# Expert tiles of 256 slots over batches of spans, with rows looked up in a table

## What was changed

Spans are taken in batches of 3, 3 and 2. A batch has one region of rows per expert, in which the expert's tokens of all its spans stand one behind another, and is worked in tiles of 256 slots: 31, 31 and 23 tiles, 85 in all, one every 8 steps. As a tile's row is not known when the program is built, VectorE writes it to a table, and SyncE reads it into a register before the load of the tokens and before the store of the results. The biases of the up products lie behind the weights as columns of float32 and are applied by ScalarE's activation and VectorE's product. The results' rows are zeroed too, the gathers of results are placed two steps apart, and 56 steps lie between the spans of a batch.

```diff
+BIG = 2 * P
+WROW = 3 * DFF + 2 * NC4
+BATCHES = ((0, 1, 2), (3, 4, 5), (6, 7))
+TILES_OF = [2 * B * P // BIG * len(v) + E - 1 for v in BATCHES]
+CAP = [B * P // BIG * len(v) for v in BATCHES]
+ROWS_OF = [BIG * (E * c + E - 1) for c in CAP]
+STRIDE = 8
...
+SPREAD = 56
...
+def batch_of(p):
+    return [z for z, spans in enumerate(BATCHES) if p in spans][0]
+def tile_of(i):
+    z = max(z for z in range(len(BATCHES)) if FIRST[z] <= i)
+    return z, i - FIRST[z]
...
 # TensorE
+            def up(i, n, ch):
+                o = (bA, bB)[n][ch // 2][:, BIG * (ch % 2):BIG * (ch % 2) + BIG]
...
-                    e.matmul(o[:, f], m.bst[:, n, f], onehot, start=True, stop=False)
-                    e.matmul(o[:, f], W[:, 2 * n, f], x[:, 0:P], start=False, stop=False)
-                    e.matmul(o[:, f], W[:, 2 * n, f], x[:, P:2 * P], start=False, stop=False)
-                    last = e.matmul(o[:, f], W[:, 2 * n + 1, f], x[:, 0:P], start=False, stop=True)
+                e.matmul(o, W[:, 2 * n, f], x[:, 0:BIG], start=True, stop=False)
+                e.matmul(o, W[:, 2 * n, f], x[:, BIG:2 * BIG], start=False, stop=False)
+                last = e.matmul(o, W[:, 2 * n + 1, f], x[:, 0:BIG], start=False, stop=True)
...
+                elif k in (14, 15):
+                    half_ = k - 14
+                    if half_ == 0:
+                        e.wait_ge(s_hl, 2 * i + 2)
+                        wait(e, s_ye, i)
+                        e.wait_ge(s_xe, min(i + 3, TILES))
...
 # ScalarE
-                    e.activation(sa, bA, ACT.Silu).then_inc(s_sa, 1)
+                    ins = e.activation(sa[:, ch, :], bA[h][:, BIG * (ch % 2):BIG * (ch % 2) + BIG], ACT.Silu,
+                                       bias=wt[i % 5][:, 3 * DFF + ch:3 * DFF + ch + 1])
...
 # GpSimd
-                if k < 2 * B:
-                    b, v = divmod(k, 2)
+                if k < 4 * B and k % 2 == 0:
+                    b, v = divmod(k // 2, 2)
                     if k == 0:
+                        done = FIRST[batch_of(p)] + TILES_OF[batch_of(p)]
                         for n in range(2):
-                            e.wait_ge(s_res[n], 16 * len(range(n, NT * (p + 1), 2)))
-                        wait(e, s_yd, 4 * p)
+                            e.wait_ge(s_res[n], 16 * len(range(n, done, 2)))
+                        wait(e, s_yd, 4 * (p - 1))
...
-                if k == -14:
+                if k == -16:
...
-                    wait(e, s_dn, i - 5)
+                    wait(e, s_dn, i - 4)
...
 # VectorE
-                    e.tensor_tensor(hb, bB, sa, ALU.mult).then_inc(s_hb, 1)
+                    ins = e.scalar_tensor_tensor(hb[:, ch, :], bB[h][:, BIG * (ch % 2):BIG * (ch % 2) + BIG],
+                                                 wt[i % 5][:, 3 * DFF + NC4 + ch:3 * DFF + NC4 + ch + 1], sa[:, ch, :], ALU.add, ALU.mult)
...
 # SyncE
+            def rows(i):
+                z, at = tile_of(i)
+                at_row = e.value_load(tab[0:1, i:i + 1], min_val=0, max_val=ROWS_OF[z] - BIG)
+                return z, bass.ds(at_row, BIG)
...
+                    z, mine = rows(i)
+                    wait(e, s_xt, i - 2)
+                    e.dma_start(xt[i % 3].rearrange("p (t c) -> p t c", t=2),
+                                m.xs[z][mine, :].rearrange("(t p) c -> p t c", t=2)).then_inc(s_xl[i % 3], 16)
+                elif k == 19:
+                    z, mine = rows(i)
+                    if i == 0:
+                        e.wait_ge(s_yz, 16 * len(BATCHES))
                     e.wait_ge(s_ye, i + 1)
...
+            def zero(n):
+                if n == 0:
                     e.wait_ge(s_z, 1)
...
+                area = m.xs[n].bitcast(F32) if n < len(BATCHES) else m.ys[n - len(BATCHES)]
+                cols = area.shape[0] * area.shape[1] // P
+                run = cols // (area.shape[0] // BIG)
+                e.dma_start(area.rearrange("(p i) c -> p (i c)", p=P).rearrange("p (n c) -> p n c", c=run),
+                            zeros[:, 0:run].rearrange("p (o c) -> p o c", o=1).broadcast_to([P, cols // run, run])).then_inc(s_xz[n] if n < len(BATCHES) else s_yz, 16)
...
-                if r == 0 and s % 16 == 0:
-                    zero(s // 16)
+                if (G + 60) % 100 == 0 and 0 <= (G + 60) // 100 < 2 * len(BATCHES):
+                    zero((G + 60) // 100)
```

More of the change, by code:

```diff
@@ L108, in lay_out @@
     m.iota8 = sb("iota8", [P, E])
[L109 removed]
+    m.iotaT = sb("iotaT", [P, max(TILES_OF)])
     m.pcol = sb("pcol", [P, 1])
@@ L114, in lay_out @@
     m.onesb = sb("onesb", [P, P], BF16)
-    m.bst = sb("bst", [P, 2, DFF], F16)
+    m.b12 = sb("b12", [P, E, 2 * NC4])
     m.b3s = sb("b3s", [P, D], F16)
-    m.wd = nc.dram_tensor("wd", [E * P, 6 * DFF], F16).ap()
-    m.xs = [nc.dram_tensor(f"xs{j}", [SLOTS, 2 * D], F16).ap() for j in range(NJ)]
-    m.ys = [nc.dram_tensor(f"ys{j}", [SLOTS, D], F32).ap() for j in range(NJ)]
+    m.wd = nc.dram_tensor("wd", [E * P, WROW], F32).ap()
+    m.xs = [nc.dram_tensor(f"xs{n}", [rows, 2 * D], F16).ap() for n, rows in enumerate(ROWS_OF)]
+    m.ys = [nc.dram_tensor(f"ys{n}", [rows, D], F32).ap() for n, rows in enumerate(ROWS_OF)]
     m.routp = sb("routp", [P, D])
@@ L213, in _ @@
                         allow_small_or_imprecise_dtypes=True))
-            step(e.iota(m.iotaT[:, :], pattern=[[1, NT]], base=0, channel_multiplier=0,
+            step(e.iota(m.iotaT[:, :], pattern=[[1, max(TILES_OF)]], base=0, channel_multiplier=0,
                         allow_small_or_imprecise_dtypes=True))
@@ L289, in _ @@
                 step(e.tensor_scalar(m.ecol[rows, :], m.pcol[rows, :], -float(WIN * n), None, ALU.add))
-            step(e.memset(m.bst[:, :, :], 0.0))
             step(e.memset(m.b3s[:, :], 0.0))
-            for kept, raw in ((m.bst[:, :, :], m.b12r), (m.b3s[:, :], m.b3r)):
+            for kept, raw in ((m.b3s[:, :], m.b3r),):
                 step(e.tensor_copy(kept[0:E], raw[0:E]))
@@ L300, in _ @@
             step(e.tensor_copy(m.w5T[:, 0:4, :].rearrange("p n d -> p (n d)"), m.ps[0][:, :]))
+            step(e.tensor_copy(m.b12[:, :, :].rearrange("p e n -> p n e"), m.ps[1][:, 256:256 + 2 * NC4 * E].rearrange("p (n e) -> p n e", e=E)))
             step(e.tensor_copy(m.w5T[:, 4:6, :].rearrange("p n d -> p (n d)"), m.ps[1][:, 0:256]))
@@ L311, in _ @@
                 src = m.raw5[:, n, :] if n < 5 else m.wq[:, :]
-                last = e.transpose(m.ps[n // 4][:, D * (n % 4):D * (n % 4) + D], src, m.ident[:, :])
+                e.transpose(m.ps[n // 4][:, D * (n % 4):D * (n % 4) + D], src, m.ident[:, :])
+            for n in range(2):
+                for j in range(NC4):
+                    last = e.transpose(m.ps[1][:, 256 + E * (NC4 * n + j):256 + E * (NC4 * n + j + 1)],
+                                       m.b12r[0:E, n, P * j:P * (j + 1)], m.ident[0:E, 0:E])
             last.then_inc(s_pe, 1)
@@ L359 @@
 TS0 = 868
-TILES = NJ * NT
+TILES = sum(TILES_OF)
+FIRST = [sum(TILES_OF[:z]) for z in range(len(BATCHES))]
+SPREAD = 56
 BUSY = 860
-GE = TS0 + STRIDE * TILES + 60
+GE = TS0 + STRIDE * TILES + 220
 FFN_LINKS = 9
@@ L387, in firsts_at @@
     return [(j, G - F0 - P * j) for j in range(NJ) if -15 <= G - F0 - P * j <= -3]
+def batch_of(p):
[3 more added lines that the diff above has]
+    return z, i - FIRST[z]
 def tiles_at(G):
-    return [(g, G - TS0 - STRIDE * g) for g in range(TILES) if -14 <= G - TS0 - STRIDE * g <= 11]
+    return [(i, G - TS0 - STRIDE * i) for i in range(TILES) if -16 <= G - TS0 - STRIDE * i <= 19]
 def results_at(G):
-    return [(p, G - TS0 - STRIDE * (NT * p + NT - 1) - 17) for p in range(NJ)
-            if 0 <= G - TS0 - STRIDE * (NT * p + NT - 1) - 17 <= 40]
+    out = []
+    for p in range(NJ):
+        z = batch_of(p)
+        k = G - TS0 - STRIDE * (FIRST[z] + TILES_OF[z] - 1) - 20 - SPREAD * (p - BATCHES[z][0])
+        if 0 <= k <= SPREAD:
+            out.append((p, k))
+    return out
 def splits_at(G):
@@ L423, in wave @@
     s_win, s_wst = [sem(f"split_loaded{n}") for n in range(RING)], [sem(f"split_stored{n}") for n in range(RING)]
-    s_whi, s_wlo, s_z, s_xz, s_ones = (sem(n) for n in ("split_high", "split_low", "zeroed", "slots_zeroed", "ones"))
+    s_whi, s_wlo, s_z, s_yz, s_ones = (sem(n) for n in ("split_high", "split_low", "zeroed", "results_zeroed", "ones"))
+    s_xz = [sem(f"rows_zeroed{n}") for n in range(len(BATCHES))]
     s_m1, s_r1, s_xn, s_tr, s_cp, s_tail, s_pool = (sem(n) for n in ("moments1", "rstd1", "normed1", "turned1", "stored1", "tails", "pooled"))
@@ L444, in wave @@
                          "turned4", "xT4", "logits"))
-    s_d, s_w, s_k, s_sel, s_rk, s_sl, s_wx, s_oh = (
-        sem(n) for n in ("gap", "gap_tanh", "chain", "chosen", "ranks", "slots", "tile_rows", "tile_onehot"))
+    s_d, s_w, s_k, s_sel, s_rk, s_sl, s_wx, s_tab = (
+        sem(n) for n in ("gap", "gap_tanh", "chain", "chosen", "ranks", "slots", "tile_weights", "tile_rows"))
     s_scat = sem("scattered")
```

(157 more changed lines are left out.)

59 lines of the change are left out of this document (19 added, 40 removed).

## The program it belongs to

```python
x = x + _L0_attn_ref(_layernorm(x), ...)     # local windows and latents
x = x + _L0_ffn_ref(_layernorm(x), ...)      # fp8 product
x = x + _L1_attn_ref(_layernorm(x), ...)     # recurrence:
        s = jnp.tanh(state @ A.T + u_t)
        s = gate_t * s + (1.0 - gate_t) * inp_t
x = x + _L1_ffn_ref(_layernorm(x), ...)      # experts:
    pr, idx = jax.lax.top_k(xt @ Wr + br, 2)
    w = jax.nn.softmax(pr, axis=-1)
    for e in range(8):                       # D 128, DFF 512
        h = jax.nn.silu(xt @ W1[e] + b1[e]) * (xt @ W2[e] + b2[e])
        y = y + (h @ W3[e] + b3[e]) * cw[:, e:e + 1]
```

## Where the time went without the edit

| | us |
|---|---|
| median of 3 runs | 2380.13 |
| lowest, highest | 2365.18, 2380.41 |
| the profiled execution | 2384.95 |
| its span in the trace | 2383.2 |
| busy: TensorE matmul | 1951.0 (82%) |
| busy: VectorE | 1206.8 (51%) |
| busy: ScalarE | 948.6 (40%) |
| busy: GpSimd | 896.7 (38%) |

### Its profile

How to read it: one execution, slowest core, us unless ns; L and a number is a source line. 1 busy time by engine, 2 the same in 40 slices (tenths; PEclk the granted TensorE clock), 3 DMA queues, 4 the chain that set the end, 5 groups by cost and what they waited for, 6 DMA issues and landing times.

```text
span 2383.2 us, 54459 instructions
## 1 busy us (share of the span) xinstructions
PE 1951.0 (82%) x20736; PEld 1565.5 (66%) x20736; DVE 1206.8 (51%) x4054; ACT 948.6 (40%) x3130; POOL 896.7 (38%) x1033
## 2 busy tenths in 40 slices
PE   1888889888888988888898898998876877876864
PEld 0555666666766766666676676677776876766863
DVE  5466555554566465575555446445453444433433
ACT  0444443333434434434433343434443533533532
POOL 3444322252252243334235134325445344244243
PEclk9998997988989969989987797879998988988987
DMA  4211600000000000000000000044657877877863
GB/s 105 72 63 58 208 2 1 2 19 2 1 19 1 2 14 6 1 7 14 1 2 19 2 1 13 11 161 151 211 188 253 282 246 237 282 238 232 282 227 111
DMA packets 145587, 223.17 MB, mean 94 GB/s; under 512 B 16961, under 2 KB 115601, under 8 KB 145329
## 3 DMA queue, kind: packets, MB, share of 16 engines
q0 software_dynamic: 34688, 161.51, 19.8%
q1 hardware_dynamic: 106752, 57.18, 8.4%
q10 hardware_dynamic: 3888, 1.00, 0.2%
HBM read 176.64 MB, written 42.99 MB: 92 GB/s over the span
## 4 chain that ended last, share of the span: by engine, by line
PE 49%; DVE 15%; POOL 13%; issue 10%; ACT 6%; DMA 5%; POOLq 0%; DVEq 0%; SPq 0%; ACTq 0%
PE psum L746 8%; POOL work L1144 5%; PE psum L560 5%; PE psum L671 4%; PE psum L679 4%; POOL xs L1134 3%; DMA work<-xs 3%; PE psum L600 3%; PE psum L623 3%; DVE work L1487 3%; ACT work L1014 2%; ACT psum L985 2%; DVE work L1364 2%; PE psum L809 1%; PE psum L806 1%
## 5 line engine op out<-in xcount | busy, mean ns | idle before, releaser
L746 PEld LDWEIGHTS psum<-work,w5T 128*128 128x128 f32 x2048 | 357.6, 214 | 249.4 <-DVE work L1364 232.1
L1364 DVE TENSOR_TENSOR work<-psum,work 128x8 f32<-128x8 f32 x1024 | 174.6, 170 | 652.5 <-ACT psum L985 644.8
L985 ACT ACTIVATE psum<-psum 128x8 f32<-128x8 f32 x1024 | 165.9, 162 | 848.8 <-PE psum L746 843.7
L746 PE MATMUL psum<-work,w5T 128*128 128x8 f32 x2048 | 395.9, 266 | 102.3 <-DVE work L1364 96.7
L560 PE MATMUL psum<-bst,identh 128*128 128x512 f16 x1064 | 426.0, 414 | 0.8 <-PEq L184 0.8
L806 PE MATMUL psum<-work,bst 128*128 128x128 f16 x1472 | 335.7, 228 | 9.3 <-DMA work<-wd,work 9.3
L809 PE MATMUL psum<-work 128*128 128x128 f16 x1472 | 336.1, 228 | 0.0
L807 PE MATMUL psum<-work 128*128 128x128 f16 x1472 | 336.0, 228 | 0.0
L808 PE MATMUL psum<-work 128*128 128x128 f16 x1472 | 336.0, 228 | 0.0
L1157 POOL DMA_INDIRECT work<-wd,work x184 | 174.2, 947 | 334.4 <-PE psum L838 307.0
L1082 POOL TENSOR_TENSOR work<-work 128x512 f32<-128x512 f32 x128 | 136.4, 1066 | 426.6 <-DVE work L1256 426.4
(11 more groups left out here) (283 smaller groups left out, 4343.4 us busy)
## 6 DMA issues: line engine op xcount, KB each, us to landing
xs<-work SPq DMA_DIRECT2D x8, 1472.0 KB, 13.4
work<-xs SPq DMA_DIRECT2D x184, 64.0 KB
ys<-work SPq DMA_DIRECT2D x184, 64.0 KB
work<-in_W SPq DMA_DIRECT2D x24, 256.0 KB, 2.8
wd<-work SPq DMA_DIRECT2D x48, 128.0 KB, 1.8
X<-in_x SPq DMA_DIRECT2D x8, 512.0 KB, 8.9
out<-X SPq DMA_DIRECT2D x8, 512.0 KB, 5.7
work<-wd,work POOLq DMA_INDIRECT x184, 5.9
```

The source lines that it names most:

```text
L746: e.matmul(U[:, B * s:B * s + B], AT, R[:, :, past:past + 1].rearrange("p b o -> p (b o)"), start=False, stop=True, skip_group_check=True) ...
L985: e.activation(u, u, ACT.Tanh).then_inc(s_th, 1)
L1364: e.tensor_tensor(R[:, :, s:s + 1].rearrange("p b o -> p (b o)"), U[:, B * s:B * s + B], g[:, :, s:s + 1].rearrange("p b o -> p (b o)"), A ...
```

## Timing with the edit

The kernel now needs 5.9% less time.

The changed kernel takes 2240.32 us (median of 4 runs, 2226.69 to 2244.81) against 2380.27 us: a ratio of 0.9413, 95% interval 0.9355 to 0.9472. The profiled execution took 2244.81 us, its span is 2243.1 us.

A forecast was written before the change was run, and what follows sets the result against it. The scan, then PE-bound tiles, set the end: 1738 (scan) + 25 (later scan end) + 323 (66 tiles) + 18 (gathers) + 55 (tail) = 2159, stated as 2155 us, range 2095 to 2235.

The forecast's parts named there:

- gathers in front of weight fetches on GpSimd: Kernel before, tiles after the scan: bursts of result gathers precede weight fetches, 0.97 and 0.95 us each, helping make tiles 4.0 us.
- PE bounds a tile; with short waits I take 4.9 us: Tiles of 256 slots after the scan: PE sets the pace, 4.9 us each; 66 tiles take 323 us instead of 613.
- TensorE's work: Per tile of 256 slots: 78 blocks of 128 columns on PE, 4.7 us at the same rate as before.
- The end of the scan: Last scan step, 1737.5 us before: 25 us later, 20 from zeroing and 5 from wider tile work.
- the first zeroing transfer: SyncE's queue among the last weight splits: 13.5 MB may hold the splits and the scan's start by about 20 us.
- the overlapped steps: Scan steps that run beside tiles: wider tile work may slow them by 5 us.
- The tail: Behind the last tile: 32 gathers at 1.25 us instead of 16, about 55 us where 32 us stood.
- The strongest way to be slower: SyncE's two register reads per tile make a tile cost 9 us, kernel about 2410 us; chance of slower 0.04.
- The allowance of 18 us for spread gathers: GpSimd after the scan: 18 us added for gathers now spread, while weight fetches fall from 184 to 85.
- forecast sum of 2159 us: Whole kernel: 1738 + 25 + 323 + 18 + 55 us, stated as 2155 us.

## Review

### Why the prediction was right in direction and wrong in size

**The main cause of the gain** is the stretch between the last scan step and the last tile's result, 616.6 us before and 403.5 us after. It has two parts, and four kernels tell them apart: tiles of 128 or 256 slots, each with the gathers of results bunched or spread. The lines show the stretch, its us, the busy us of PE, PEld, DVE, ACT and POOL, the granted clock, the DMA share and GB/s; in order: 128 slots bunched (the kernel before), 128 spread, 256 bunched, 256 spread (the changed kernel).

```profile
1737.50:2354.10 616.60, 468.97 (x7255) 440.83 (x7253) 253.24 (x479) 257.25 (x620) 251.69 (x262) 0.92 0.73 242
```

```profile
1717.90:2262.20 544.30, 442.44 (x7254) 414.14 (x7253) 254.75 (x491) 255.61 (x620) 260.62 (x271) 0.97 0.83 276
```

```profile
1776.60:2244.60 468.00, 326.59 (x3625) 283.45 (x3624) 240.35 (x575) 230.72 (x535) 173.98 (x175) 0.92 0.55 167
```

```profile
1787.50:2191.00 403.50, 301.71 (x3624) 264.07 (x3624) 241.73 (x575) 230.22 (x535) 176.39 (x175) 1.00 0.62 193
```

The larger tile is worth 141 to 149 us of the stretch and the spacing of the gathers 64 to 72. In the time of the whole kernel the two come out alike, because the larger tile also ends the scan later and lengthens the tail. With spacing alone the old kernel took 2298.38 us instead of 2385, and the changed kernel with its gathers bunched again took 2299.38 us instead of 2240. So spacing is worth 87 or 59 us, and the larger tile 58 us with spread gathers or 86 with bunched ones.

In the larger tile's part a steady 256 slots take 5.92 us instead of 2 x 3.23 = 6.46, and fewer slots are left after the scan: the traces have 67 result copies of 256 slots there, 17,152 slots, instead of 155 of 128, 19,840. Of the 2,688 fewer slots 1,792 are padding that the whole kernel no longer has (85 x 256 against 184 x 128 slots), and the others were worked during the longer scan. At the old pace the fewer slots are 2,688 / 128 x 3.23 = 68 us; the pace gives 67 x 0.54 = 36 us. The rest, some 37 us, is longer tiles that the old kernel with spread gathers still had.

**The bunches in the old kernel** were named in the forecast as gathers in front of weight fetches on GpSimd. That was the smaller part of what the profile showed: VectorE, in its program order, stood 86.6 us for gathered results, and the tiles' products stood behind it. With those additions moved 20 steps later the old kernel gained 43 us, and TensorE's wait for weights rose from 6.9 to 51.5 us; with the gathers spread as well, the two waits were 21.8 and 5.0 us. So the forecast's wait existed, hidden behind another one. The Trainium skill, page "PSUM — Partial Sum Buffer", section "Engine vs sequencer instructions", says that the queues of ScalarE, VectorE and GpSimd are strict first-in, first-out; the trace agrees, with those 86.6 us on VectorE. With bunched gathers TensorE's granted clock in the stretch was 0.92, with spread ones 0.97 and 1.00, so part of a bunch's price may be slower matmuls beside the waiting; no run separates the two.

**The step that failed** is the size of a tile: "PE bounds a tile; with short waits I take 4.9 us". A steady tile took 5.92 us, and over some 66 tiles that is most of what the forecast missed. TensorE's work was sized well: it was put at 4.7 us, and the steady tile without the wait below is 5.92 - 1.46 = 4.46 us. The wait was not short. This kernel keeps the turned (transposed) tokens and the result of the down product in one bank of PSUM, the memory of TensorE's products. So the down product waits until ScalarE has copied the tokens out, and that copy stands behind four silu pieces of the tile before: 87.6 us of waiting in 60 tiles, 1.5 us each. With the tokens turned into a bank of their own, and the two waits for the shared bank left out, the steady tile took 4.63 us and the kernel 2179.6 us, inside the range that was given. The wait could be read in the diff (the down product waits for a copy two tiles ahead). The forecast compared the engines' sums and did not follow the order of ScalarE's work. Moving the copy four steps up instead did not help: 5.41 us per tile, but 24.7 us later at the end of the scan and 2255.11 us in all, since the copy then kept the second cast, and the scan's tanh, waiting. The Trainium skill, page "PSUM — Partial Sum Buffer", section "PSUM bank collisions raise a hardware error", asks to guard PSUM with semaphores by bank and quadrant, or more simply by bank, and not by address. The kernel's waits follow the simple form; the runs here show only what the guard costs, not a collision.

**The end of the scan** was forecast 25 us later, 20 for the first zeroing transfer and 5 for the overlapped steps, and came 50 us later. The hold-up by the zeroing was right: the first scan step slipped by 15 us, from 256.8 to 271.8, ScalarE stood 22.2 us for a weight split, and with the zeroing 60 steps later the first step was back at 253.5 us and the kernel took 2214.42 us. Mis-sized was the wider tile's effect on the overlapped steps. From the first up product to the last scan step it is 175.5 us before and 192.0 us after, 16.5 more (put at 5). The lines have the columns of those above: the kernel before, then the changed one.

```profile
1562.00:1737.50 175.50, 157.88 (x1845) 142.09 (x1846) 87.47 (x323) 76.34 (x286) 74.53 (x74) 0.90 0.54 181
```

```profile
1595.50:1787.50 192.00, 169.00 (x1414) 132.54 (x1415) 97.11 (x351) 89.37 (x316) 48.20 (x46) 0.86 0.36 114
```

Two other kernels with tiles of 128 took 170.4 and 170.9 us there. Of three others with tiles of 256 and ScalarE's order as changed, two took 188.6 and 192.0 us, and one 186.2 us at a granted clock of 0.89. At nearly the old clock (0.90) the stretch is thus still about 11 us longer than before, and the rest goes with a lower clock; what in the wider tile costs it, no run took apart. The remaining 18.5 us lie between the first scan step and the first up product: 1305.2 us before, 1323.7 after. Other executions of the same programs up to there took 1298.5 and 1312.7 with the old front, and 1316.8 and 1317.9 with the new one. So a part of the 18.5 us is scatter, and the cause of the rest stays open.

**The tail**, from the last result copy to the end, was right: 32 gathers in a row behind the last tile instead of 16, forecast 55 us, measured 52.1.

**The strongest way to be slower**, SyncE's two register reads per tile making a tile cost 9 us, did not occur. A read took 0.27 us (median), and tiles ran at an even 5.92 us. The allowance of 18 us for spread gathers was not needed either: the changed kernel's VectorE waited 1.0 us for gathers between 1830 and 2180 us. What was longer than a steady tile came before any result gather: the first five tiles behind the scan took 6.6 to 8.8 us, 11 us more than five steady ones, while the last span was still being normed, ranked and scattered.

**The sum.** 24.5 us at the end of the scan and 62.5 us in the tiles, less 2.9 us in the tail, are 84 us above the forecast sum of 2159 us, which gives the span of 2243.1 us. The direction and both additions (zeroing, tail) held; the tile's wait and the overlapped steps carry the miss.

### What to carry to other kernels

Where two stages share a PSUM bank, follow the guard through the program order of the engine that frees it: the price is whatever stands before the freeing copy, and it does not show in any engine's busy sum. Here work that waits for gathers belonged far behind them, and the gathers far apart, in each engine's program order; when one such wait is removed, look for the next wait of the same bunch before counting the gain. A large early transfer on a queue that also carries small urgent ones was paid for by an urgent one here: 22.2 us of waiting for one 256 KB load.

### What the runs showed that was not expected

In the changed kernel's trace a gather on GpSimd costs the same for 128 rows of 512 bytes as for 128 rows of 6,176: 0.95 us (median), and, where one follows another, 0.30 us before the next. VectorE's add and multiply of 128x256 from PSUM with a column as its first addend takes 0.479 us, so four pieces for 256 slots (1.92 us) cost more than the two plain products of 128x512 they stand for (1.38 us). While the zeroing ran, in runs of 1 KB, the core's transfers moved 343 to 358 GB/s from 180 to 216 us, as this line of GB/s in 40 slices of 180 to 240 us shows:

```profile
GB/s 358 353 352 349 350 347 345 349 343 351 349 350 354 350 353 351 348 349 349 347 349 349 347 348 272 306 208 144 167 153 39 7 0 0 186 163 0 0 5 0
```
